# Attention in a small transformer kernel: another order of projection, scores and query products within a slot

## The chip, the cores and the metric

The kernel runs on one core of a Trainium2 chip. The metric is the time of one execution on the device in microseconds (us); of several runs the median counts. The core has five engines with a queue of instructions each: TensorE (PE in the rows, its weight loads PEld), VectorE (DVE), ScalarE (ACT), GpSimd (POOL) and SyncE (SP, here only for DMAs). They run side by side and wait for each other by semaphores.

## What is computed

The reference takes 128 sequences of 200 token ids, looks up 64-wide embeddings, runs two layers of a spectral filter with a feed-forward block, then one block of causal attention with a bias linear in distance (eight heads of 32), then a mixture of 16 experts of which two are used per token. The part that the change touches is:

```python
h = h + _L0_attn_ref(_layernorm(h, axis=-1), Wq, Wk, Wv, Wo, bo)
# inside: B, T = 128, 200; H, D = 8, 32; slope[h] = 2 ** -(h + 1)
q, k, v = (x @ Wq), (x @ Wk), (x @ Wv)            # each (B, H, T, D)
wei = einsum('bhtd,bhsd->bhts', q, k) / sqrt(D) + slope[h] * (s - t)
wei = softmax(where(s <= t, wei, -inf), axis=-1)
out = einsum('bhts,bhsd->bhtd', wei, v)
return out.reshape(B, T, H * D) @ Wo + bo
```

## The kernel before

The program is a row of stages, one after the other: embedding, twice filter and feed-forward, attention, experts. Attention works on 64 units. A unit is four tiles of 100 tokens, that is two sequences. The work on a unit is a pipeline of five stages, each a step behind the one before: in one step, unit `f` is normalized (stage 0), `n` is turned (1), `a` is projected and its row maxima are found (2), `b` gets its scores (3), `c` is weighed and goes through the output product (4). `run_steps` unrolls the first eight and the last four steps, and puts the 56 steps between into a hardware loop whose body holds four steps. Each step has eight slots `p`, one per head, and each engine has its own list of what it does in a slot. The order on an engine is the order of that list; semaphores do the rest.

The names that matter, with their lines:

- **Projection** (`project`, L1073): two matmuls of the head's combined matrix `w_a` with both parts of x (`x1` high, `x2` low, both fp16) into `g_ps`. ScalarE copies it to `gs` (L968, the high part), VectorE then writes the remainder into the lower half (L1032, the low part). In slot p this is for head p+1. There is one `g_ps`, so the next projection waits for the low part (`g_low`).
- **Query products** (`query_rows`, L1094 to L1100): six matmuls of `gs` with x into `max_ps`; VectorE takes the maxima of the blocks (L1038). There is one `max_ps`, so the next query product waits for the maximum (`max_done`).
- **Key rows** (`key_rows`, L1121 and L1124): eight matmuls, the scores of two heads into `score_ps`. ScalarE takes the exponential into `probs` (L932), GpSimd masks and adds blocks (L866, L870). The next key rows wait for the exponential (`probs_done`). Slot p handles pair p-3 of unit `b`, or in the first three slots the last pairs of unit `c`.
- **Weighing** (`weigh`, L1138 and L1144): eight heads at a time, 16 matmuls with the values and 8 that sum the weights, into `pv_ps`, four heads side by side in strips of 32 columns of the array. ScalarE inverts the sums by logarithm and exponential (`invert`, L908 and L912), VectorE multiplies (`divide`, L983).
- **Others**: `turn` (L1062) with `x1` (L925) and `x2` (L998); `values` (L1085) with `v` (L900); `turn_maxima` (L1110) with `max_rows` (L919) and a DMA from SP's queue (L883), which the first key rows of a unit wait for (`max_in`); `out_project` (L1158) with `y` (L961); `turn_back` (L1165) with the addition to x (L1044); the normalization (L942, L952, L956, L1005 to L1023). They share one PSUM tile, `misc`, one after the other.

On TensorE a slot before is: key rows; one of the others or a weighing; projection; query product. On ScalarE: exponential; others; high part. On VectorE: others; low part; block maximum.

Of the kernel before, what the change touches and what calls it, by code (L numbers as in the profile page):

```python
# [27 lines left out]
T = 100  # L28
# [7 lines left out]
PAIR = 4  # L36
# [732 lines left out]
def attention(nc, g, d):  # L769
# [3 lines left out]
    with ExitStack() as ctx:  # L773
# [72 lines left out]
        with nc.Block() as block:  # L846
# [42 lines left out]
            def _(act):  # L889
# [3 lines left out]
                def step(unit, has, later):  # L893
                    f, n, a, b, c = (unit(k) for k in range(5))

                    def values(k):
                        act.wait_ge(v_full, 2 * a.n + k + 1)
                        if later(2, 2):
                            act.wait_ge(pv_full, 2 * a.n - 3 + k)
# [14 lines left out]
                    for p in range(slots):  # L914
# [6 lines left out]
                        if p == 2 and has(1, units):  # L921
                            act.wait_ge(turned, n + 1)
                            if later(1, 4):
                                act.wait_ge(score_full, 8 * (n - 3))
                            act.activation(x1[:, n.way], misc[:, 0:PT], ACT.Copy).then_inc(x1_done, 1)  # L925
                        if key_pair(p, has):
# [17 lines left out]
                        if p == 5 and has(4, units):  # L944
                            invert(1)
                        if p == 6 and has(2, units):
                            values(1)
                        if p == 6 and has(0, units):
# [8 lines left out]
                        if p == 7 and has(4, units):  # L957
                            act.wait_ge(y_full, c + 1)
                            if later(4, 1):
                                act.wait_ge(back_full, c.n)  # L960
                            act.activation(y[:], misc[:, 0:S], ACT.Identity, bias=g.y_bias[:, 2:3]).then_inc(y_done, 1)  # L961
                        if projection(p, has):
                            stage, h = projection(p, has)
                            u = unit(stage)
                            act.wait_ge(g_full, 8 * u.n + h + 1)
                            if later(stage, 2):
                                act.wait_ge(score_full, 8 * u.n - 11 + h // 2)
                            act.activation(gs[:, u.parity, h], g_ps[:, 0:PT], ACT.Copy, scale=1.0 / WS).then_inc(g_high, 1)  # L968
# [4 lines left out]
            def _(dve):  # L973
                dve.wait_ge(placed, 2)

                def step(unit, has, later):
# [8 lines left out]

                    for p in range(slots):
                        if p == 0 and has(3, units):

# [7 lines left out]
                        if p == 2 and has(1, units):  # L996
                            dve.wait_ge(x1_done, n + 1)
                            dve.tensor_tensor(x2[:, n.way], misc[:, 0:PT], x1[:, n.way], ALU.subtract).then_inc(x2_done, 1)  # L998
                        if p == 2 and has(4, units):
                            divide(0)  # L1000
# [10 lines left out]
                        if p == 5 and has(0, units):  # L1011
# [4 lines left out]
                        if p == 6 and has(4, units):  # L1016
                            divide(1)
                        if p == 7 and has(0, units):
                            twice = [T, PAIR, 2, C - 1]
                            dve.wait_ge(rstd_done, f + 1)  # L1020
                            if later(0, 2):
                                dve.wait_ge(turned, f - 1)
                            dve.tensor_tensor(xn[:, f.parity, :, :, 0:C - 1],  # L1023
                                              bcast(centered[:, f.parity, :, 0:C - 1].unsqueeze(2), twice),
                                              bcast(rstd[:, f.parity].unsqueeze(2).unsqueeze(3), twice), ALU.mult)\
                               .then_inc(xn_done, 1)
                        if projection(p, has):
                            stage, h = projection(p, has)
                            u = unit(stage)
                            dve.wait_ge(g_high, 8 * u.n + h + 1)  # L1030
                            low = gs[C:2 * C, u.parity, h]
                            dve.scalar_tensor_tensor(out=low, in0=g_ps[C:2 * C, 0:PT], scalar=1.0 / WS, in1=low,  # L1032
                                                     op0=ALU.mult, op1=ALU.subtract).then_inc(g_low, 1)
                        if has(2, units):
# [687 lines left out]
```

## Time and profile before

| what | us |
|---|---|
| median of 3 runs | 3513.17 (3512.77 to 3514.11) |
| the profiled execution | 3514.39 |
| its span, first to last instruction | 3512.6 |

The mean granted clock of TensorE over the span is 0.926 of full speed. The page gives the busy time of each engine and the costliest groups; the timeline lists instructions in order of time. Durations of matmuls are modelled at their end, so the distance from one start to the next says more than the length of one. Attention runs from about 1043 to 2503 us.

### The profile page before, as it was taken

How to read it: one execution, taken by the hardware profiler on the slowest of the kernel's cores; microseconds unless marked ns; L12 is line 12 of the kernel's file. 1: busy time of each engine (PE TensorE's matmuls, PEld its weight loads, DVE VectorE, ACT ScalarE, POOL GpSimd, SP SyncE). 2: the span in 40 equal slices, each digit the busy share in tenths (PEclk: the TensorE clock that was granted, in tenths of full speed). 3: DMA queues.
4: the chain of work that ended last, by engine and by line, in shares of the span. 5: the costliest groups of instructions: out<-in, count | busy, mean ns of one | idle time of the engine just before them, and what ended most of it. 6: DMA issues, size and time to landing. Idle time of an engine off the chain costs nothing. (4 is left out here: it accounts for less than half of the span.)

```text
span 3512.6 us, 79964 instructions
## 1 busy us (share of the span) xinstructions
PE 2762.7 (79%) x26641; PEld 1860.3 (53%) x26641; DVE 2252.3 (64%) x4740; ACT 1538.4 (44%) x3255; POOL 1797.9 (51%) x2178
## 2 busy tenths in 40 slices
PE   1000498898878888888888888888799999999998
PEld 1000374476436666666666666666455555555555
DVE  3444317814877766666666667667477777777776
ACT  0000016613655656555555556556333333333333
POOL 5777307812863444444434444444366666666666
PEclk8555699999999999999999999999799999999999
DMA  2000010010000000000000000000266566666655
GB/s 62 18 18 18 24 44 1 0 33 19 0 0 2 2 2 2 2 2 2 2 2 2 2 2 2 2 2 2 77 223 224 215 226 225 217 222 223 221 216 197
DMA packets 98651, 241.90 MB, mean 69 GB/s; under 512 B 46856, under 2 KB 62929, under 8 KB 98454
## 3 DMA queue, kind: packets, MB, share of 16 engines
q1 hardware_dynamic: 87002, 231.46, 18.6%
q0 software_dynamic: 8192, 6.63, 1.0%
q8 instruction: 163, 2.67, 0.3%
q10 hardware_dynamic: 3260, 0.86, 0.1%
q14 instruction: 34, 0.28, 0.0%
HBM read 230.04 MB, written 8.40 MB: 68 GB/s over the span
## 5 line engine op out<-in xcount | busy, mean ns | idle before, releaser
L866 POOL TENSOR_TENSOR a_probs<-a_probs 100x200 f32<-100x200 f32 x512 | 310.9, 607 | 825.8 <-ACT a_probs L932 825.7
L1290 POOL TENSOR_TENSOR m_weighted<-m_weighted,m_gate_bc 128x400 f32<-128x400 f32 x384 | 431.3, 1129 | 403.2 <-ACT m_weighted L1375 403.2
L1032 DVE SCALAR_TENSOR_TENSOR a_gs<-a_g_ps,a_gs 64x400 f16<-64x400 f32 x512 | 295.6, 577 | 409.5 <-ACT a_gs L968 403.5
L1437 DVE SCALAR_TENSOR_TENSOR m_weighted<-m_h,moe_neg_b,m_gate_bc 128x400 f32<-128x400 f32 x640 | 392.1, 630 | 220.2 <-PE m_h L1558 217.8
L523 PE MATMUL conv<-x_stream,circulant 100*100 (+1 forms) x1024 | 224.1, 395 | 349.2 <-PEq L261 342.7
L932 ACT ACTIVATE a_probs<-a_score_ps 100x600 f32<-100x600 f32 x512 | 343.2, 670 | 327.8 <-PE a_score_ps L1124 327.8
L1558 PE MATMUL m_h<-m_xt,moe_w_pairs 64*128 64x400 f32 x2048 | 457.2, 535 | 0.5
L1375 ACT ACTIVATE m_weighted<-m_h,moe_b_sb 128x400 f32<-128x400 f32 x384 | 227.5, 592 | 443.3 <-PE m_h L1558 443.1
L1038 DVE TENSOR_REDUCE a_block_max<-a_max_ps 100x6 f32<-100x600 f32 x512 | 401.1, 783 | 16.7 <-PE a_max_ps L1100 0.8
L1577 PE MATMUL m_y_ps<-m_weighted,moe_w_sb 128*64 128x200 f32 x4096 | 399.5, 337 | 0.0
L523 PEld LDWEIGHTS conv<-x_stream,circulant 100*100 100x100 f32 x1024 | 188.8, 187 | 384.0 <-issue 349.5
L968 ACT ACTIVATE a_gs<-a_g_ps 128x400 f16<-128x400 f32 x512 | 255.6, 499 | 243.8 <-PE a_g_ps L1073 238.9
L1577 PEld LDWEIGHTS m_y_ps<-m_weighted,moe_w_sb 128*64 128x64 f32 x4096 | 277.0, 137 | 151.8 <-issue 82.8
L1121 PE MATMUL a_score_ps<-a_gs,a_x 128*100 128x200 f16 x2048 | 314.2, 254 | 47.8 <-issue 43.1
L870 POOL TENSOR_SCALAR_AFFINE_SELECT a_probs<-a_probs 100x400 f32<-100x400 f32 x512 | 307.2, 600 | 34.1 <-ACT a_probs L932 34.1
L432 POOL DMA_INDIRECT found<-in_item_emb,index x256 | 282.4, 1103 | 74.8 <-issue 69.8
L1073 PE MATMUL a_g_ps<-a_x,w_a_sb 128*128 128x400 f16 x1024 | 265.2, 341 | 64.6 <-DVE a_gs L1032 61.6
L1094 PE MATMUL a_max_ps<-a_mask,ident_ones_sb 100*100 100x200 bf16 x1024 | 177.3, 255 | 122.1 <-DVE a_block_max L1038 121.8
L1124 PE MATMUL a_score_ps<-a_gs,a_x 128*100 128x100 f16 x2048 | 263.9, 211 | 0.0
L1094 PEld LDWEIGHTS a_max_ps<-a_mask,ident_ones_sb 100*100 100x100 bf16 x1024 | 97.9, 125 | 273.5 <-issue 258.3
L1558 PEld LDWEIGHTS m_h<-m_xt,moe_w_pairs 64*128 64x128 f32 x2048 | 175.0, 186 | 114.1 <-issue 69.7
L1121 PEld LDWEIGHTS a_score_ps<-a_gs,a_x 128*100 128x100 f16 x2048 | 201.1, 128 | 52.8 <-issue 47.3
(179 smaller groups left out, 5300.3 us busy)
## 6 DMA issues: line engine op xcount, KB each, us to landing
m_gate_bc<-gate_dram SPq DMA_DIRECT2D x256, 800.0 KB, 4.1
circulant<-kernels SPq DMA_DIRECT2D x32, 312.5 KB
out<-m_result SPq DMA_DIRECT2D x64, 100.0 KB
found<-in_item_emb,index POOLq DMA_INDIRECT x256, 2.6
gate_dram<-m_gate_rows SPq DMA_DIRECT2D x64, 25.0 KB, 3.8
a_gs<-a_max_rows SPq DMA_DIRECT2D x64, 6.2 KB, 1.8
moe_w_sb<-in_w SPq DMA_DIRECT2D x1, 512.0 KB
moe_w_pairs<-in_w SPq DMA_DIRECT2D x2, 256.0 KB
```

What stands on the lines that cost most here:

```text
L432: pool.indirect_dma_start(out=found[:, u.way, j, :], out_offset=None, in_=d.item_emb, in_offset=bass.IndirectOffsetOnAxis(ap=index[:, u.wa ...
L523: mm = pe.matmul(conv[:, u.parity, k, c, :], circulant[:, u.parity, c, stay * T:(stay + 1) * T], source.rearrange("p b c -> p (b c)"), sta ...
L866: pool.tensor_tensor(blocks(j)[:, :, 3], blocks(j)[:, :, 1], blocks(j)[:, :, 2], ALU.add)\
L870: pool.affine_select(diagonal, diagonal, pattern=[[0, 2], [0, 2], [1, T]], compare_op=ALU.is_ge, fill=0.0, base=0, channel_multiplier=-1)\
L932: act.activation(probs[:, 2 * j:2 * j + 2, 0:3 * T], score_ps[:, :, 0:3 * T], ACT.Exp)\
L1032: dve.scalar_tensor_tensor(out=low, in0=g_ps[C:2 * C, 0:PT], scalar=1.0 / WS, in1=low, op0=ALU.mult, op1=ALU.subtract).then_inc(g_low, 1)
L1038: dve.tensor_reduce(block_max[:, :, p, :], max_ps[:, :, 0:3 * T].rearrange("p b (k t) -> p b k t", k=3), AX.X, ALU.max).then_inc(max_done, 1)
L1121: pe.matmul(score_ps[:, k, 0:S], x[:, u.way, of(q, 0)], gs[:, u.parity, h, both(q)], start=(part == 0), stop=False, skip_group_check=True)
L1290: pool.tensor_tensor(weighted[:, e % 8], weighted[:, e % 8], gate_bc[:, e], ALU.mult)\
L1437: dve.scalar_tensor_tensor(out=weighted[:, s % 8], in0=h_ps[:, s % 4, 0:PT], scalar=g.moe_neg_b1[:, s:s + 1], in1=gate_bc[:, s], op0=ALU.m ...
L1558: pe.matmul(h_ps[:, (first + k) % 4, 0:PT], g.moe_w1_pairs[rows, first // 2], xt[rows, b.way], start=True, stop=True).then_inc(up_full, 1)
L1577: mm = pe.matmul(y_ps[k * C:(k + 1) * C, u.parity, 0:half], g.moe_w2[:, e, :], weighted[:, e % 8, k * half:(k + 1) * half], start=False, s ...
```

## The change

Only lists of `attention` change. On TensorE a slot is now: projection; key rows; others or a weighing; query product. The weighing is issued in groups of four heads, each with its own waits and its own increment of `pv_full`, two groups one right behind the other in slots 0 and 4; the counts that others wait for are changed to match. On ScalarE the high part comes ahead of the exponential; `invert` is parted into `log_sums`, last in slots 0 and 4, and `invert`, first in slots 1 and 5. On VectorE the maximum of head p-1 stands at the head of slot p, ahead of the low part of head p+1. Some of the others move by a slot. No instruction that computes is added or taken away.

```diff
 ScalarE
-                    def invert(q):
-
-                        act.wait_ge(pv_full, 2 * c.n + q + 1)
+                    def log_sums(q):
+                        act.wait_ge(pv_full, 4 * c.n + 2 * q + 2)
                         if q or later(4, 1):
                             act.wait_ge(inv_done, 2 * c.n + q)
                         act.activation(log_sum[:], pv_ps[:, :, S:2 * S], ACT.Ln).then_inc(log_done, 1)
+
+                    def invert(q):
+
                         act.wait_ge(log_done, 2 * c.n + q + 1)
...
+                        if p in (1, 5) and has(4, units):
+                            invert(p // 4)
+                        if projection(p, has):
...
+                            act.activation(gs[:, u.parity, h], g_ps[:, 0:PT], ACT.Copy, scale=1.0 / WS).then_inc(g_high, 1)
                         if key_pair(p, has):
...
-                                act.wait_ge(pv_full, 2 * u.n - 1 + j // 4)
+                                act.wait_ge(pv_full, 4 * u.n - 3 + j // 2)
...
-                        if p == 1 and has(4, units):
-                            invert(0)
-                        if p == 3 and has(2, units):
+                        if p == 1 and has(1, units):
...
+                            act.activation(x1[:, n.way], misc[:, 0:PT], ACT.Copy).then_inc(x1_done, 1)
+                        if p == 2 and has(2, units):
                             values(0)
...
+                        if p in (0, 4) and has(4, units):
+                            log_sums(p // 4)
+                        if p == 5 and has(2, units):
                             values(1)
...
 VectorE
+                    def maxima(u, h):
+                        dve.wait_ge(max_full, 8 * u.n + h + 1)
...
                     for p in range(slots):
+                        if p == 2 and has(1, units):
+                            dve.wait_ge(x1_done, n + 1)
+                            dve.tensor_tensor(x2[:, n.way], misc[:, 0:PT], x1[:, n.way], ALU.subtract).then_inc(x2_done, 1)
                         if p == 0 and has(3, units):
+                            maxima(b, NH - 1)
...
+                        if p and has(2, units):
+                            maxima(a, p - 1)
+                        if projection(p, has):
...
+                        if p in (1, 5) and has(4, units):
+                            divide(p // 4)
...
 TensorE
-                    def weigh(q):
+                    def weigh(stage, group):
...
+                        u, q = unit(stage), group // 2
+                        if q or later(stage, 1):
+                            pe.wait_ge(heads_done, 2 * u.n + q)
+                        pe.wait_ge(v_done, 2 * u.n + q + 1)
+                        pe.wait_ge(blocks_added, 8 * u.n + 2 * group + 2)
+                        bank = group % 2
+                        heads = [(j, 4 * bank + j, 4 * group + j) for j in range(4)]
...
                     for p in range(slots):
+                        if projection(p, has):
+                            project(*projection(p, has))
                         if key_pair(p, has):
                             key_rows(*key_pair(p, has))
                         if p == 0 and has(4, units):
-                            weigh(0)
+                            weigh(4, 0)
+                            weigh(4, 1)
...
-                        if p == 3 and has(2, units):
+                        if p == 2 and has(2, units):
                             values(0)
                         if p == 4 and has(4, units):
-                            weigh(1)
+                            weigh(4, 2)
+                            weigh(4, 3)
                         if p == 5 and has(2, units):
                             values(1)
+                        if p == 6 and has(4, units):
+                            out_project()
                         if p == 7 and has(4, units):
-                            out_project()
-                        if projection(p, has):
-                            project(*projection(p, has))
+                            turn_back()
                         if has(2, units):
                             query_rows(p)
-                        if p == 7 and has(4, units):
-                            turn_back()
```

## Rows read from the trace of the kernel before

**Rows 1.** The page: busy us, share of span, instructions by engine.

```profile
PE 2762.7 (79%) x26641; PEld 1860.3 (53%) x26641; DVE 2252.3 (64%) x4740; ACT 1538.4 (44%) x3255; POOL 1797.9 (51%) x2178
```

**Rows 2.** Windows view, six rounds: busy us (instructions) by engine, clock, DMA.

```profile
1353.45:1895.56 542.11, 453.54 (x5932) 337.29 (x5930) 369.84 (x624) 320.66 (x673) 223.23 (x384) 0.97 0.01 2
```

**Rows 3.** Timeline, TensorE: projections of nine slots; start us, us, engine, line.

```profile
1806.84 0.50 PE L1073 MATMUL a_g_ps<-a_x,w_a_sb 128*128 128x400 f16 x2
...
1809.37 0.51 PE L1073 MATMUL a_g_ps<-a_x,w_a_sb 128*128 128x400 f16 x2 [0.69 <-DVE a_gs L1032]
...
1811.88 0.51 PE L1073 MATMUL a_g_ps<-a_x,w_a_sb 128*128 128x400 f16 x2
...
1815.69 0.51 PE L1073 MATMUL a_g_ps<-a_x,w_a_sb 128*128 128x400 f16 x2
...
1817.44 0.50 PE L1073 MATMUL a_g_ps<-a_x,w_a_sb 128*128 128x400 f16 x2
...
1819.89 0.34 PE L1073 MATMUL a_g_ps<-a_x,w_a_sb 128*128 128x400 f16 x1 [0.45 <-DVE a_gs L1032]
...
1822.69 0.51 PE L1073 MATMUL a_g_ps<-a_x,w_a_sb 128*128 128x400 f16 x2
...
1826.29 0.50 PE L1073 MATMUL a_g_ps<-a_x,w_a_sb 128*128 128x400 f16 x2
...
1828.00 0.51 PE L1073 MATMUL a_g_ps<-a_x,w_a_sb 128*128 128x400 f16 x2
```

**Rows 4.** Timeline and waits view, TensorE at a turn of the loop.

```profile
1799.67 0.56 PE L1121 MATMUL a_score_ps<-a_gs,a_x 128*100 128x200 f16 x2 [3.46 <-issue]
...
1804.33 0.35 PE L1110 MATMUL a_misc<-ident_sb,a_row_max 100*32 100x100 f32 x1
...
PE a_score_ps L1121 <- issue: 43.1, 13, 3.6
```

**Rows 5.** Timeline, ScalarE and VectorE: high and low part, slot 0.

```profile
1826.83 0.50 ACT L968 ACTIVATE a_gs<-a_g_ps 128x400 f16<-128x400 f32 x1 [1.70 <-PE a_g_ps L1073]
...
1827.37 0.58 DVE L1032 SCALAR_TENSOR_TENSOR a_gs<-a_g_ps,a_gs 64x400 f16<-64x400 f32 x1 [1.41 <-ACT a_gs L968]
```

**Rows 6.** Timeline, ScalarE and VectorE in slot 5.

```profile
1817.77 0.50 ACT L908 ACTIVATE a_log_sum<-a_pv_ps 128x400 f32<-128x400 f32 x1
...
1818.30 0.54 ACT L912 ACTIVATE a_inv_sum<-a_log_sum 128x400 f32<-128x400 f32 x1
...
1818.74 0.49 ACT L968 ACTIVATE a_gs<-a_g_ps 128x400 f16<-128x400 f32 x1
...
1819.26 0.58 DVE L1032 SCALAR_TENSOR_TENSOR a_gs<-a_g_ps,a_gs 64x400 f16<-64x400 f32 x1 [0.65 <-ACT a_gs L968]
```

**Rows 7.** Timeline, ScalarE and TensorE in slot 6.

```profile
1821.00 0.50 ACT L968 ACTIVATE a_gs<-a_g_ps 128x400 f16<-128x400 f32 x1
...
1821.86 0.90 PE L1158 MATMUL a_misc<-a_heads_out,w_o_sb 128*64 128x200 f32 x8
```

**Rows 8.** Timeline, VectorE in slot 2: first and last of four operations.

```profile
1809.34 0.78 DVE L1038 TENSOR_REDUCE a_block_max<-a_max_ps 100x6 f32<-100x600 f32 x1
...
1811.24 0.58 DVE L1032 SCALAR_TENSOR_TENSOR a_gs<-a_g_ps,a_gs 64x400 f16<-64x400 f32 x1
```

**Rows 9.** Timeline, TensorE: query product of slot 7 to weighing's end.

```profile
1823.07 0.34 PE L1094 MATMUL a_max_ps<-a_mask,ident_ones_sb 100*100 100x200 bf16 x2
...
1823.52 0.38 PE L1165 MATMUL a_misc<-ident_sb,a_y 128*100 128x128 f32 x2
...
1823.74 0.34 PE L1121 MATMUL a_score_ps<-a_gs,a_x 128*100 128x200 f16 x2
...
1824.36 1.23 PE L1138 MATMUL a_pv_ps<-a_probs,a_v 100*32 100x200 f32 x32
...
1826.19 0.26 PE L1110 MATMUL a_misc<-ident_sb,a_row_max 100*32 100x100 f32 x1
```

**Rows 10.** The page, DMA issues: KB each, us to landing.

```profile
a_gs<-a_max_rows SPq DMA_DIRECT2D x64, 6.2 KB, 1.8
```

More of the change, by code:

```diff
@@ L920, in step @@
                                .then_inc(max_rows_done, 1)
[L921 to L925, printed above, removed]
+                        if p in (1, 5) and has(4, units):
+                            invert(p // 4)
+                        if projection(p, has):
+                            stage, h = projection(p, has)
+                            u = unit(stage)
+                            act.wait_ge(g_full, 8 * u.n + h + 1)
+                            if later(stage, 2):
+                                act.wait_ge(score_full, 8 * u.n - 11 + h // 2)
+                            act.activation(gs[:, u.parity, h], g_ps[:, 0:PT], ACT.Copy, scale=1.0 / WS).then_inc(g_high, 1)
                         if key_pair(p, has):
@@ L943, in step @@
                                .then_inc(squared_done, 1)
-                        if p == 5 and has(4, units):
-                            invert(1)
-                        if p == 6 and has(2, units):
+                        if p in (0, 4) and has(4, units):
+                            log_sums(p // 4)
+                        if p == 5 and has(2, units):
                             values(1)
-                        if p == 6 and has(0, units):
+                        if p == 6 and has(4, units):
+                            act.wait_ge(y_full, c + 1)
+                            if later(4, 1):
+                                act.wait_ge(back_full, c.n)
+                            act.activation(y[:], misc[:, 0:S], ACT.Identity, bias=g.y_bias[:, 2:3]).then_inc(y_done, 1)
+                        if p == 7 and has(0, units):
                             act.wait_ge(squares_done, f + 1)
@@ L995, in step @@
                                .then_inc(row_max_done, 1)
[L996 to L1000, printed above, removed]
+                        if p == 1 and has(2, units) and later(2, 1):
+                            dve.wait_ge(row_max_done, 2 * a.n)
+                        if p and has(2, units):
+                            maxima(a, p - 1)
+                        if projection(p, has):
+                            stage, h = projection(p, has)
+                            u = unit(stage)
+                            dve.wait_ge(g_high, 8 * u.n + h + 1)
+                            low = gs[C:2 * C, u.parity, h]
+                            dve.scalar_tensor_tensor(out=low, in0=g_ps[C:2 * C, 0:PT], scalar=1.0 / WS, in1=low,
+                                                     op0=ALU.mult, op1=ALU.subtract).then_inc(g_low, 1)
+                        if p == 0 and has(1, units):
+                            twice = [T, PAIR, 2, C - 1]
+                            dve.wait_ge(rstd_done, n + 1)
+                            if later(1, 2):
+                                dve.wait_ge(turned, n - 1)
+                            dve.tensor_tensor(xn[:, n.parity, :, :, 0:C - 1],
+                                              bcast(centered[:, n.parity, :, 0:C - 1].unsqueeze(2), twice),
+                                              bcast(rstd[:, n.parity].unsqueeze(2).unsqueeze(3), twice), ALU.mult)\
+                               .then_inc(xn_done, 1)
+                        if p in (1, 5) and has(4, units):
+                            divide(p // 4)
                         if p == 3 and has(0, units):
@@ L1010, in step @@
                                                      scalar=-1.0 / C, in1=x, op0=ALU.mult, op1=ALU.add).then_inc(centred, 1)
-                        if p == 5 and has(0, units):
+                        if p == 6 and has(0, units):
                             dve.wait_ge(squared_done, f + 1)
@@ L1015, in step @@
                             dve.tensor_reduce(squares[:, f.parity], squared[:, f.parity], AX.X, ALU.add).then_inc(squares_done, 1)
[L1016 to L1034, printed above, removed]
-                            dve.wait_ge(max_full, 8 * a.n + p + 1)
-                            if p == 0 and later(2, 1):
-                                dve.wait_ge(row_max_done, 2 * a.n)
-                            dve.tensor_reduce(block_max[:, :, p, :],
-                                              max_ps[:, :, 0:3 * T].rearrange("p b (k t) -> p b k t", k=3),
-                                              AX.X, ALU.max).then_inc(max_done, 1)
                         if p == 7 and has(4, units):
```

36 lines of the change are left out of this document (12 added, 24 removed).

## Prediction

> **What bounds the kernel now.** I read the page first: no engine is busy for more than 79% of the span [rows 1], so waits between engines matter. The diff touches only `attention`, where 64 units of four tiles run, each in eight slots. The windows view over six rounds of the loop (four units each) gives 542.11/6 = 90.35 us a round [rows 2]. TensorE is busy there for 84%, VectorE 68%, ScalarE 59%, GpSimd 41%, so none is full. Then the order of time. One instruction marks a slot on TensorE: the projection (L1073). From one projection to the next, for slots 1 to 7 and 0, it takes 2.53, 2.51, 3.81, 1.75, 2.45, 2.80, 3.60 and 1.71 us, in all 21.16 [rows 3]. Four units would be 84.6; the other 5.7 us of a round are the loop's turn [rows 4].
>
> What sets a slot is a ring of three engines: projection, the copy of its high part on ScalarE (L968), the low part on VectorE (L1032), next projection. Each needs the one before, as there is one `g_ps`. Undisturbed it takes 1826.29 to 1828.00, 1.71 us: copy at +0.54, low part at +1.08 [rows 3, 5]. Longer slots have something standing in the ring. In slot 5 the projection starts at 1817.44, but the copy only at 1818.74, because an exponential, a logarithm and the inverse's exponential precede it in ScalarE's order: 1.30 us instead of 0.54 [rows 3, 6]. In slot 6 the copy starts 1.11 us after the projection (four activations precede it), and out_project then holds the next projection until 1822.69 [rows 3, 7]. In slot 2 VectorE is full: block maximum, second part of x, division, low part, from 1809.34 to 1811.82 without a gap, 2.48 us [rows 8]. Slots 3 and 7 hold the two weighings on TensorE, 1.8 us each [rows 9].
>
> **The change, part by part.** (1) The copy goes ahead of the exponential in each slot, and the projection ahead of the key rows. The ring is then free of that exponential. VectorE's cyclic order of low part and maximum stays (low p+1, maximum p), since the maximum is only written a slot later.
> (2) Logarithm and inverse are parted: the logarithm stands last in slots 0 and 4, behind the weighing; the inverse stands first in slots 1 and 5.
> (3) The weighing stays in slots 0 and 4, but the projection now precedes it, and both halves of a weighing are issued one behind the other, each with its own waits. After it comes the query product, and then at once a projection whose low part was made under the weighing.
> (4) Moved: values(0) and the first part of x a slot earlier, divisions a slot earlier, out_project and its copy from slot 7 to 6, squares to 6, logarithm and exponential of the variance to 7, the normalized x to slot 0 of the next step.
>
> Now each slot, by start-to-start pitches. On TensorE: projection 0.35 (estimate: 1822.69 to 1823.07, 0.38, with a pause), query product 0.45, turn_back 0.22, key rows 0.62, weighing 1.83 (1824.36 to 1826.19), turn of the maxima 0.10 [rows 3, 9], out_project 0.83 [rows 3, 7].
>
> Slot 1: the logarithm starts about 0.1 after the weighing's end (an estimate; before, it never waits for that end within a full step). It needs 0.53 and the inverse 0.44 until the next starts [rows 6]; with the row copy of the maxima between, the high-part copy starts some 0.67 after the projection, not 0.54. So 1.71 + 0.12 = 1.83.
> Slot 2: VectorE's four operations remain: 2.48. TensorE's values(0) now waits for the second part of x, in the same slot; that is made before the maximum, so it is ready at least 0.78 + 0.58 before the slot ends, and the wait is hidden. If it were not, 0.5 us.
> Slot 3: only the ring, 1.71.
> Slot 4: TensorE alone: 0.35 + 0.62 + 1.83 + 0.45 = 3.25, plus the split.
> Slot 5: logarithm 0.53 and inverse 0.44 after the weighing's end, against query product and projection (0.45 + 0.5): the copy is late by under 0.1: 1.77.
> Slot 6: 0.35 + 0.62 + 0.83 + 0.45 = 2.25, less 0.03 as the waits in the 0.62 go to weighings: 2.22. The division, now in slot 5, ends well before out_project asks for it.
> Slot 7: 1.71; turn_back lies in the ring's slack.
> Slot 0: 0.35 + 0.62 + 1.83 + 0.10 + 0.45 = 3.35, plus the split. Under these, VectorE does the last maximum (0.78), row maxima, low part (0.58) and the normalized x; each is done before it is needed.
>
> The split has no row. It adds one set of three waits per weighing. The nearest row: key rows to weighing takes 0.62, with such a set [rows 9]; eight matmuls of key rows alone can't take less than the 0.45 of the six of a query product [rows 9], so a set costs between nothing and 0.17; a gain is excluded, the matmuls being the same. I take 0.10. On such waits the Trainium skill ("Advanced Engine Details and Errata", Network/Comms) gives 50 to 100 ns for reading a semaphore from a sequencer. By that, six more waits a unit would be 0.3 to 0.6 us, an estimate, and the total 6 to 25 us above mine; no row shows waits one by one.
>
> Sum: 1.83 + 2.48 + 1.71 + 3.35 + 1.77 + 2.22 + 1.71 + 3.45 = 18.52 against 21.16, a gain of 2.64. Slots 1, 5 and 6 bring 1.96 of it, the weighing slots with their neighbours 0.65. Steps 4 to 65 of 68 hold all of projections, scores and weighing: 62 x 2.64 = 164 us. The six others I count at nothing.
>
> The turn of the loop: TensorE stops for 43.1/13 = 3.3 us [rows 4], and then runs at the lower level (1.2 GHz): key rows and weighing take 4.66 us (1799.67 to 1804.33) instead of 2.45 [rows 4, 9]. Afterwards TensorE is the sole bound of slot 0, so projection and query product (0.80) are also doubled where before part of the loss fell into a ring's slack: 3.3 + 2.2 + 0.8 = 6.3 against 5.7. That could be 0 to 1.5 a turn; I take 0.9 with the ring of slot 1, for 13 turns 12 us. The other engines' turns are hidden: VectorE's row maxima are wanted only 5 us after TensorE resumes.
>
> SP's one DMA a unit is not moved in its queue, but is behind the logarithm now: row copy, 1.8 us to land [rows 10], wanted by the key rows of slot 3, some 4.6 us after slot 1 begins. Cover about 2 us. GpSimd gets each exponential about 0.6 us later in the slot, and needs 223.23/192 = 1.16 of a slot's 1.71 or more [rows 2]; the last sum that slot 4's weighing wants is finished about 0.2 us before the first half and 1.1 us before the second half, which is the one that asks for it.
>
> 164 - 12 = 152. From the profiled execution (3514.4: span 3512.6 and 1.8 around it) that is 3362; the median lies 1.2 lower: **3361 us**.
>
> **Rivals.** *First: the logarithm still stands in the ring.* ScalarE takes its work in order, and the new wait for the weighing's end stands before the inverse and the high-part copy of slots 1 and 5. For it: the copy of slot 5 starts only when logarithm and inverse are off, though its projection is long done [rows 6]. Against it: by my sums both fit beside query product and projection, with 0.1 over. If slots 1 and 5 stay at their 2.53 and 2.45, 62 x 1.38 = 86 us go: 3447; half of it 3404. The Trainium skill ("Perfetto Trace Analysis", Tensor Engine Instruction) calls ACT a strict FIFO; by that rule everything behind the logarithm waits with it, and the trace agrees: 1.30 us from projection to copy.
> *Second, slower: the split weighing loses the overlap of its four column strips.* Four heads run side by side in strips of 32 columns; the split returns to the same PSUM region after four matmuls, not eight. If each must wait for the one before, a weighing of 1.83 could double: 2 x 1.83 x 62 = 227 us, so 3588. It turns into a loss from 1.83 + 152/124 = 3.06 us a weighing. Against it: in the old order too each strip is returned to after four.
> *Third: no change.* Were the maximum and query product the ring that binds (maximum 0.78, pause, query product, next maximum), moving the copy would bring nothing: 3513. Against it: that ring is about 1.6 us, under the 1.71 [rows 5, 9].
> *Fourth: more.* No cost for split and turn, slot 1 at 1.71: 62 x 2.95 = 183 us, 3330.
>
> **How the numbers follow.** Forecast with its size errors (3335 to 3395): 0.68. First rival (3395 to 3447): 0.17. Second: 0.06. Third: 0.04. Fourth, or better: 0.05. The range leaves out the second and third, and the worst of the first: 3330 to 3430. A measurement of this kernel can tell about 0.2% from no change, 7 us; so faster 0.90, same 0.04, slower 0.06.
>
> **What would show it.** In the profile after: four units without a turn at 18.2 to 18.9 us each; the high-part copy some 0.55 after its projection in most slots and under 0.75 in slots 1 and 5; slot 2 still 2.5 with VectorE full; weighings under 2.1 us; a turn of 6 to 7 us; TensorE busy in a unit for over 90%. Wrong if the copy of slots 1 and 5 starts after 1 us, if a weighing takes over 2.5, if TensorE stops within slots for the key rows' DMA or GpSimd's sums, or if ScalarE or VectorE hold up slot 0 at the turn.

## The result, and the profile after

The changed kernel takes 3349.81 us (median of 4, 3344.76 to 3352.19), the kernel before 3513.12 beside it: a ratio of 0.9533, 95% interval 0.9516 to 0.9549. That is 163 us less; 152 had been forecast. The page's line of busy times and five rounds of the loop (four units each) in the windows view, as in [rows 1, 2]:

```profile
PE 2737.3 (82%) x26641; PEld 1896.0 (57%) x26641; DVE 2238.3 (67%) x4740; ACT 1564.2 (47%) x3255; POOL 1804.1 (54%) x2178
...
1322.71:1723.76 401.05, 370.26 (x4946) 293.29 (x4945) 304.12 (x520) 275.19 (x562) 187.68 (x320) 0.97 0.01 2
```

A round now takes 401.05/5 = 80.2 us instead of 90.35. TensorE is busy for 92% of it instead of 84%. Nearly all of the gain lies in the attention stage. It begins and ends with ScalarE's loads of its tables; the source view gives their starts, first in the kernel before, then in the changed one:

```profile
L890 ACT ACT_TABLE_LOAD  x1: 1283/1283/1283, 1040.5 to 1040.5; - x1
...
L1365 ACT ACT_TABLE_LOAD  x1: 1283/1283/1283, 2503.6 to 2503.6; - x1
...
L890 ACT ACT_TABLE_LOAD  x1: 1283/1283/1283, 1040.0 to 1040.0; - x1
...
L1371 ACT ACT_TABLE_LOAD  x1: 1283/1283/1283, 2341.7 to 2341.7; - x1
```

So attention took 1463.1 us and takes 1301.7, 161.4 less. Its slots, by the projections on TensorE (L1073 is now L1076), for slots 1 to 7 and 0, as in [rows 3]:

```profile
1341.76 0.50 PE L1076 MATMUL a_g_ps<-a_x,w_a_sb 128*128 128x400 f16 x2
...
1343.57 0.51 PE L1076 MATMUL a_g_ps<-a_x,w_a_sb 128*128 128x400 f16 x2
...
1345.96 0.51 PE L1076 MATMUL a_g_ps<-a_x,w_a_sb 128*128 128x400 f16 x2
...
1347.75 0.51 PE L1076 MATMUL a_g_ps<-a_x,w_a_sb 128*128 128x400 f16 x2
...
1351.04 0.50 PE L1076 MATMUL a_g_ps<-a_x,w_a_sb 128*128 128x400 f16 x2
...
1352.82 0.51 PE L1076 MATMUL a_g_ps<-a_x,w_a_sb 128*128 128x400 f16 x2
...
1355.10 0.50 PE L1076 MATMUL a_g_ps<-a_x,w_a_sb 128*128 128x400 f16 x2
...
1357.34 0.51 PE L1076 MATMUL a_g_ps<-a_x,w_a_sb 128*128 128x400 f16 x2 [0.49 <-DVE a_gs L1016]
...
1360.68 0.50 PE L1076 MATMUL a_g_ps<-a_x,w_a_sb 128*128 128x400 f16 x2
```

| slot | 1 | 2 | 3 | 4 | 5 | 6 | 7 | 0 | unit |
|---|---|---|---|---|---|---|---|---|---|
| before | 2.53 | 2.51 | 3.81 | 1.75 | 2.45 | 2.80 | 3.60 | 1.71 | 21.16 |
| forecast | 1.83 | 2.48 | 1.71 | 3.35 | 1.77 | 2.22 | 1.71 | 3.45 | 18.52 |
| after | 1.81 | 2.39 | 1.79 | 3.29 | 1.78 | 2.28 | 2.24 | 3.34 | 18.92 |

Over all units of the loop without a turn the medians are the same to 0.01. One slot stands out: slot 7, 0.53 over the forecast.

**Slots 4 and 5: the logarithm.** TensorE and ScalarE from the weighing on, as in [rows 6]:

```profile
1348.72 0.72 PE L1143 MATMUL a_pv_ps<-a_probs,a_v 100*32 100x200 f32 x16
...
1350.56 0.37 PE L1097 MATMUL a_max_ps<-a_mask,ident_ones_sb 100*100 100x200 bf16 x2
...
1350.69 0.50 ACT L907 ACTIVATE a_log_sum<-a_pv_ps 128x400 f32<-128x400 f32 x1 [0.89 <-PE a_pv_ps L1148]
...
1351.23 0.54 ACT L914 ACTIVATE a_inv_sum<-a_log_sum 128x400 f32<-128x400 f32 x1
...
1351.67 0.48 ACT L931 ACTIVATE a_gs<-a_g_ps 128x400 f16<-128x400 f32 x1
```

The weighing starts at 1348.72 and the query product behind it at 1350.56: 1.84 us in two pieces, as before in one [rows 9]. The logarithm starts 0.13 after that, the inverse runs under the projection that starts at 1351.04, and the copy (L931) starts 0.63 after the projection; it was 1.30 [rows 3, 6].

**Slot 2: VectorE full**, the four operations of [rows 8], in the order division, second part of x, maximum, low part:

```profile
1343.54 0.57 DVE L985 TENSOR_TENSOR a_heads_out<-a_pv_ps,a_inv_sum 128x400 f32<-128x400 f32 x1
...
1344.04 0.56 DVE L996 TENSOR_TENSOR a_x<-a_misc,a_x 128x400 f16<-128x400 f32 x1
...
1344.52 0.77 DVE L990 TENSOR_REDUCE a_block_max<-a_max_ps 100x6 f32<-100x600 f32 x1
...
1345.32 0.58 DVE L1016 SCALAR_TENSOR_TENSOR a_gs<-a_g_ps,a_gs 64x400 f16<-64x400 f32 x1
```

From 1343.54 to 1345.90 there is no gap.

**Slot 7: what was missed.** TensorE's key rows (first and last pair of matmuls), then copy and low part; the projection is at 1355.10:

```profile
1355.44 0.33 PE L1124 MATMUL a_score_ps<-a_gs,a_x 128*100 128x200 f16 x2
...
1355.87 0.25 PE L1127 MATMUL a_score_ps<-a_gs,a_x 128*100 128x100 f16 x2
...
1356.17 0.50 ACT L931 ACTIVATE a_gs<-a_g_ps 128x400 f16<-128x400 f32 x1 [1.00 <-PE a_score_ps L1127]
...
1356.70 0.58 DVE L1016 SCALAR_TENSOR_TENSOR a_gs<-a_g_ps,a_gs 64x400 f16<-64x400 f32 x1 [0.62 <-ACT a_gs L931]
```

The copy starts 1.07 us after its projection, and the bracket says until when ScalarE was idle: the key rows' last matmul (L1127). A copy that should need only the projection waits for scores. The low part is late with it, and the next projection, that of slot 0, waits 0.49 us for it (the bracket at 1357.34 above).

**The turn of the loop**, waits view, as in [rows 4]:

```profile
PE a_g_ps L1076 <- issue: 43.1, 13, 3.6
PE a_g_ps L1076 <- DVE a_gs L1016: 23.5, 47, 0.6
```

TensorE's stop is what it was, 43.1/13 = 3.3 us. But a round is only 80.2 - 4 x 18.92 = 4.5 us longer than four units, where before it was 5.7. The second line is slot 0's wait for the low part. It stands in units without a turn only: at a turn the stop ("issue") comes in the same place and covers it.

### The profile page after: what moved, and what is told of

The parts are those of the page before. It is cut to its first block and busy times, and to the rows that moved or that the text cites. A ratio compares the mean times of both kernels' runs of the same rounds, so it can differ in the third digit from the quotient of the medians.

```text
span 3350.4 us, 80274 instructions
## 1 busy us (share of the span) xinstructions
PE 2737.3 (82%) x26641; PEld 1896.0 (57%) x26641; DVE 2238.3 (67%) x4740; ACT 1564.2 (47%) x3255; POOL 1804.1 (54%) x2178
## 5 line engine op out<-in xcount | busy, mean ns | idle before, releaser
L931 ACT ACTIVATE a_gs<-a_g_ps 128x400 f16<-128x400 f32 x512 | 256.5, 501 | 216.9 <-PE a_g_ps L1076 150.9
L938 ACT ACTIVATE a_probs<-a_score_ps 100x600 f32<-100x600 f32 x512 | 343.2, 670 | 20.4 <-PE a_score_ps L1127 11.8
L1076 PE MATMUL a_g_ps<-a_x,w_a_sb 128*128 128x400 f16 x1024 | 265.9, 342 | 78.9 <-issue 43.1
L1124 PE MATMUL a_score_ps<-a_gs,a_x 128*100 128x200 f16 x2048 | 312.0, 252 | 5.3 <-ACT a_probs L938 5.3
L1127 PE MATMUL a_score_ps<-a_gs,a_x 128*100 128x100 f16 x2048 | 262.8, 210 | 0.0
L1124 PEld LDWEIGHTS a_score_ps<-a_gs,a_x 128*100 128x100 f16 x2048 | 218.4, 128 | 67.6 <-ACT a_probs L938 5.5
L1127 PEld LDWEIGHTS a_score_ps<-a_gs,a_x 128*100 128x100 f16 x2048 | 219.2, 127 | 0.0
L1103 PE MATMUL a_max_ps<-a_x,a_gs 128*100 128x200 f16 x1024 | 197.5, 252 | 0.0
```

The source lines that it names most:

```text
L1124: pe.matmul(score_ps[:, k, 0:S], x[:, u.way, of(q, 0)], gs[:, u.parity, h, both(q)], start=(part == 0), stop=False, skip_group_check=True)
L1127: mm = pe.matmul(score_ps[:, k, S:3 * T], x[:, u.way, of(q, 1)], gs[:, u.parity, h, of(q, 1)], start=False, stop=(part == 1), skip_group_c ...
```

## The experiments

All are compared with the kernel before on the same chip; the changed kernel was run again beside `eight_steps`, `gs_div` and `all_three`. Unless another base is named, the edit is to the changed kernel. The last column is read from the traces. What a turn costs is read there too: the slots around a stop, less the same slots' medians.

| run | median us | ratio to before | unit without a turn, us |
|---|---|---|---|
| changed kernel, again | 3346.90 | 0.9529 [0.9513, 0.9545] | 18.91 |
| `key_rows_first` | 3476.54 | 0.9893 [0.9877, 0.9910] | 20.39 |
| `exponential_first` | 3644.03 | 1.0379 [1.0361, 1.0396] | 23.69 |
| `copy_first_alone` | 3755.46 | 1.0696 [1.0678, 1.0714] | 24.98 |
| `inverse_behind` | 3397.75 | 0.9677 [0.9660, 0.9693] | 19.54 |
| `weighing_whole` | 3351.11 | 0.9544 [0.9528, 0.9560] | 18.90 |
| `gs_four` | 3326.37 | 0.9473 [0.9457, 0.9489] | 18.47 |
| `division_later` | 3339.75 | 0.9504 [0.9488, 0.9519] | 18.65 |
| `eight_steps` | 3328.10 | 0.9482 [0.9466, 0.9498] | 18.89 |
| `gs_div` | 3317.80 | 0.9454 [0.9438, 0.9470] | 18.20 |
| `all_three` | 3277.96 | 0.9336 [0.9321, 0.9352] | 18.19 |

> The changed kernel unaltered, as the measure for the other three on the same chip: 3345 to 3352 us, the ratio to the kernel before 0.952 to 0.955 under every theory.

It came out so, and serves as the measure for the others.

### Which half of the reordering brings the gain

**Key rows first.**

```diff
 TensorE, in each slot
-                        if projection(p, has):
-                            project(*projection(p, has))
                         if key_pair(p, has):
                             key_rows(*key_pair(p, has))
+                        if projection(p, has):
+                            project(*projection(p, has))
```

> The changed kernel with one part undone: on TensorE the key rows stand ahead of the projection again, as before; ScalarE and VectorE keep the new order. Theory (a slot is as long as the longest of the ring projection, high part, low part, and TensorE's own sum): the query product, which follows the projection, waits for the block maximum about 0.9 us after the projection starts, and key rows and all else then stand between it and the next projection. Slots come to about 2.4, 2.5, 3.8, 1.9, 2.4, 2.8, 3.6 and 1.8 (slots 1 to 7 and 0), together 21.2 instead of 18.9: nearly all the gain gone, 3470 to 3510 us. Rival (the gain comes from ScalarE's order, TensorE's place for the projection matters little): 3350 to 3400 us.

3476.54 us, as the theory had it and not the rival; but the slots are about 2.30 us wherever there is no weighing (2.26 to 2.33), not the list expected, and the reason is another one. A slot of its timeline (key rows L1124, projection L1076, copy L931, exponential L938, next key rows):

```profile
1702.60 0.37 PE L1124 MATMUL a_score_ps<-a_gs,a_x 128*100 128x200 f16 x2 [0.45 <-ACT a_probs L938]
...
1703.17 0.50 PE L1076 MATMUL a_g_ps<-a_x,w_a_sb 128*128 128x400 f16 x2
...
1703.71 0.50 ACT L931 ACTIVATE a_gs<-a_g_ps 128x400 f16<-128x400 f32 x1 [0.77 <-PE a_g_ps L1076]
...
1704.11 0.66 ACT L938 ACTIVATE a_probs<-a_score_ps 100x600 f32<-100x600 f32 x1
...
1704.97 0.34 PE L1124 MATMUL a_score_ps<-a_gs,a_x 128*100 128x200 f16 x2
```

The expected wait of the query product for the maximum doesn't bind. The ring that binds is key rows, projection, copy, exponential, next key rows: 0.57 + 0.54 + 0.40 + 0.86 = 2.37 in this slot, 2.30 in most. The exponential, put behind the copy, has tied the key rows to the projection.

**Exponential first.**

```diff
 ScalarE, in each slot: the block of the copy (L926 to L931) goes back behind that of the exponential
```

> The changed kernel with one part undone: on ScalarE the exponential stands ahead of the copy of the high part again; TensorE keeps the projection first. Theory (ring): the copy can then start only when key rows and exponential are off, some 1.75 us after the projection instead of 0.55, so each slot without a weighing takes about 2.9 us; the two slots with a weighing stay at 3.3. A unit of 24 us, 5.3 more than the changed kernel: 3640 to 3690 us, slower than before the change. Rival (the exponential costs the ring only its own length, as the copy is short and off the path): 62 units x 6 slots x 0.2 us at most, under 3430 us.

3644.03 us, as expected, and slower than before the change. One slot (projection, exponential, copy, low part, next projection):

```profile
1703.20 0.51 PE L1076 MATMUL a_g_ps<-a_x,w_a_sb 128*128 128x400 f16 x2 [0.97 <-DVE a_gs L1016]
...
1704.28 0.67 ACT L931 ACTIVATE a_probs<-a_score_ps 100x600 f32<-100x600 f32 x1 [1.35 <-PE a_score_ps L1127]
...
1704.85 0.50 ACT L939 ACTIVATE a_gs<-a_g_ps 128x400 f16<-128x400 f32 x1
...
1705.38 0.58 DVE L1016 SCALAR_TENSOR_TENSOR a_gs<-a_g_ps,a_gs 64x400 f16<-64x400 f32 x1 [0.46 <-ACT a_gs L939]
...
1706.01 0.51 PE L1076 MATMUL a_g_ps<-a_x,w_a_sb 128*128 128x400 f16 x2 [0.33 <-DVE a_gs L1016]
```

The ring now holds key rows and exponential: the copy starts 1.65 us after the projection, and the slot takes 2.81. The change's other moves are all still in this run.

**The copy first, alone, in the kernel before.**

```diff
 kernel before, ScalarE, in each slot
+                        if projection(p, has):
...
+                            act.activation(gs[:, u.parity, h], g_ps[:, 0:PT], ACT.Copy, scale=1.0 / WS).then_inc(g_high, 1)
                         if key_pair(p, has):
...
-                        if projection(p, has):
...
-                            act.activation(gs[:, u.parity, h], g_ps[:, 0:PT], ACT.Copy, scale=1.0 / WS).then_inc(g_high, 1)
```

> The kernel before with one part of the change alone: on ScalarE the copy of the high part stands ahead of the exponential (and of max_rows and the first part of x); all other orders are those of before. Theory (from the run with the key rows first: then a ring of key rows, projection, copy and exponential binds, 2.30 us a slot, as the next key rows wait for the exponential): a unit of about 20.4 instead of 21.1, some 34 us less than before, 3470 to 3490 us. Rival (the gain of that run came from the other moves, the inverse and the weighing's place): 3505 us or more.

The copy passes the exponential and what stood between the two; the row copy of the maxima (slot 1) and the first part of x (slot 2) stay ahead of it, other than the text above says. Theory and rival were both wrong: 3755.46 us, 245 more than before. Its timeline around a weighing (key rows L1121, weighing L1138, projection L1073, copy L932, exponential L939, next key rows):

```profile
1729.66 0.37 PE L1121 MATMUL a_score_ps<-a_gs,a_x 128*100 128x200 f16 x2 [0.48 <-ACT a_probs L939]
...
1730.36 1.23 PE L1138 MATMUL a_pv_ps<-a_probs,a_v 100*32 100x200 f32 x32
...
1732.19 0.51 PE L1073 MATMUL a_g_ps<-a_x,w_a_sb 128*128 128x400 f16 x2
...
1732.74 0.50 ACT L932 ACTIVATE a_gs<-a_g_ps 128x400 f16<-128x400 f32 x1 [2.65 <-PE a_g_ps L1073]
...
1733.14 0.66 ACT L939 ACTIVATE a_probs<-a_score_ps 100x600 f32<-100x600 f32 x1
...
1733.86 0.37 PE L1121 MATMUL a_score_ps<-a_gs,a_x 128*100 128x200 f16 x2 [0.71 <-ACT a_probs L939]
```

The ring is the one just seen, but in the order of before the weighing stands between key rows and projection, and so in the ring: 4.20 us from key rows to key rows. I had carried over the 2.30 of a kernel that has the projection ahead of the weighing. So in the kernel before, the copy first costs 245 us by itself. In the changed kernel, where the weighing stands behind the projection, the copy first without the projection ahead of the key rows still gives 34 us of the 163 (`key_rows_first`); with the projection first but the copy behind the exponential it is 133 us slower than before (`exponential_first`). Most of the gain needs both. The projection first alone in the kernel before was not run, nor were the other moves (values, out_project, the divisions) one by one, so what each of these is worth is not shown.

### The new waits

**The inverse behind the exponential.**

```diff
 ScalarE
-                        if p in (1, 5) and has(4, units):
-                            invert(p // 4)
                         if projection(p, has):
...
                                .then_inc(probs_done, 1)
+                        if p in (1, 5) and has(4, units):
+                            invert(p // 4)
```

> The changed kernel with the inverse in slots 1 and 5 behind the exponential instead of ahead of the copy; the logarithm stays where the change puts it. Theory (the inverse costs the ring about 0.1 us ahead of the copy, as it falls under query product and projection; behind the exponential it comes 1.1 us later, and VectorE, whose division stands ahead of slot 2's other work, waits for it): slot 1 some 0.1 shorter, slot 2 some 0.45 longer, together 62 x 0.35 = 22 us more than the changed kernel, 3362 to 3375 us. Rival of the prediction (logarithm and inverse stand in the ring): taking the inverse out gains up to 62 x 2 x 0.5 us: 3290 to 3340 us.

3397.75 us, 51 more than the changed kernel run again, so the rival of the prediction falls: ahead of the copy the inverse takes next to nothing from the ring (slot 1 gets 0.02 shorter without it). The size was missed: slot 2 grew by 0.43 as expected, but slot 6 by 0.21 too; 62 units make 40 us of that, and in its trace the thirteen turns cost 63.5 us instead of 54.7. VectorE waits for the inverse, here in its waits view (total, times, longest); the changed kernel has no such row:

```profile
DVE a_heads_out L985 <- ACT a_inv_sum L914: 57.4, 114, 0.5
```

**The weighing in one piece.**

```diff
 TensorE (and the counts of pv_full on ScalarE)
-                            weigh(4, 0)
-                            weigh(4, 1)
+                            weigh(0)
...
-                            weigh(4, 2)
-                            weigh(4, 3)
+                            weigh(1)
```

> The changed kernel with each weighing of eight heads in one piece again, with one set of waits and one increment. Theory (from the trace of the changed kernel: 1.83 us from the weighing's start to what follows, as before, so the second set of waits costs nothing): as the changed kernel, 3343 to 3353 us. Rival (the prediction's term: 0.10 us per weighing, 62 x 2 x 0.10 = 12 us): 3332 to 3340 us.

3351.11 us, no less than with the split (3349.81 and 3346.90): the split costs nothing that this can measure. The weighing of slot 4 and the query product behind it:

```profile
1703.43 1.23 PE L1141 MATMUL a_pv_ps<-a_probs,a_v 100*32 100x200 f32 x32
...
1705.27 0.37 PE L1097 MATMUL a_max_ps<-a_mask,ident_ones_sb 100*100 100x200 bf16 x2
```

1.84 us, as in two pieces.

### What is late next

**Four buffers of gs.**

```diff
-        gs = sb("gs", [2 * C, 2, NH, PT], F16)
+        gs = sb("gs", [2 * C, 4, NH, PT], F16)
...
-                            if later(stage, 2):
-                                act.wait_ge(score_full, 8 * u.n - 11 + h // 2)
-                            act.activation(gs[:, u.parity, h], ...
+                            if later(stage, 4):
+                                act.wait_ge(score_full, 8 * u.n - 27 + h // 2)
+                            act.activation(gs[:, u.way, h], ...
```

> The changed kernel with four buffers of gs instead of two, and the copy's wait for the scores of the unit that had the buffer relaxed to match. In the changed kernel slot 7 takes 2.24 us, where 1.71 had been forecast; its copy starts 1.07 us after the projection. Theory: that copy, of head 0 of the next unit, goes into a buffer which the key rows of the same slot still read, and those now come after the projection, so it waits for them. With four buffers slot 7 takes 1.7 to 1.8 and the time is 62 x 0.5 = 31 us less than 3350: 3315 to 3325 us. Rival (ScalarE is late there for another reason, the copy of the output rows or the exponential): 3345 to 3355 us.

The projection of a slot 7 and its copy:

```profile
1698.53 0.50 PE L1076 MATMUL a_g_ps<-a_x,w_a_sb 128*128 128x400 f16 x2
...
1699.15 0.50 ACT L931 ACTIVATE a_gs<-a_g_ps 128x400 f16<-128x400 f32 x1 [0.55 <-PE a_g_ps L1076]
```

0.62 us instead of 1.07, waiting for the projection (L1076), and slot 7 is 1.79 instead of 2.24. The ratio falls by 0.0060 to 0.0056 against the two runs of the changed kernel, 20 to 21 us: the mechanism is shown. The 0.45 of a unit without a turn, times 62, would be 28. But at a turn the stop had covered the wait that is now gone: beyond its stop, a turn with 3.4 us at 1.2 GHz costs 1.62 us here and 1.15 in the changed kernel. Thirteen times 0.47 is 6 us, which leaves 22.

**The lighter slot 2.**

```diff
 VectorE: division of slot 1 to slot 3, second part of x behind the maximum of slot 2, sums and centering from slot 3 to 4
 ScalarE: square from slot 4 to 5, values(0) from slot 2 to 3; TensorE: values(0) from slot 2 to 3
```

> The changed kernel with slot 2's load on VectorE made lighter: the first division goes to slot 3, sums and centering from slot 3 to 4, the square on ScalarE to slot 5, values(0) to slot 3, and the second part of x stands behind the maximum of slot 2. Theory (slot 2, 2.39 us, is VectorE's sum of four operations, and nothing else): slot 2 falls to about 1.95, slot 3 rises from 1.79 to about 1.9, so 62 x 0.33 = 20 us less: 3325 to 3335 us. Rival (slot 2 waits on TensorE for the second part of x, or slot 3 takes what slot 2 gives): 3345 to 3355 us.

0.9504, 9 to 10 us less than the changed kernel, half of what was expected (the two intervals still touch; the slots say it more firmly). Slot 3 stays at 1.80, so it doesn't give back. But slot 2 stops at 2.12 instead of 1.95:

```profile
1579.38 0.78 DVE L990 TENSOR_REDUCE a_block_max<-a_max_ps 100x6 f32<-100x600 f32 x1
...
1580.19 0.57 DVE L1010 TENSOR_TENSOR a_x<-a_misc,a_x 128x400 f16<-128x400 f32 x1
...
1580.80 0.58 DVE L1016 SCALAR_TENSOR_TENSOR a_gs<-a_g_ps,a_gs 64x400 f16<-64x400 f32 x1
...
1581.43 0.51 PE L1076 MATMUL a_g_ps<-a_x,w_a_sb 128*128 128x400 f16 x2 [0.51 <-DVE a_gs L1016]
```

Three operations remain, 2.0 us from the maximum's start to low part's end, and the maximum can't start before 1579.38, 0.06 after the projection, as the query product ahead of it ends only at 1579.34. The 0.27 that a unit gains would make 16 us; in this trace the thirteen turns cost 60.6 us, where the changed kernel's two traces have 57.2 and 54.7.

**Eight steps in the loop's body.**

```diff
-                run_steps(pe, units + 4, 8, units, step, ways=4)      # and the same on the other engines
+                run_steps(pe, units + 4, 8, units, step, ways=8)
```

The buffers are still taken in turn by four.

> The changed kernel with eight steps instead of four in the body of attention's loop, so that it turns 6 times instead of 13 between its first and last round; nothing else. Theory (a turn costs what five rounds of the changed kernel show, 80.2 us against four units of 18.9, some 4.6 us, and it comes with the turn): 7 x 4.6 = 32 us less, 3315 to 3322 us. Rival (TensorE stops because its instructions have to be fetched, so that a body twice as long stops as often, or the other engines' longer lists stop too): 3345 us or more, with 12 or more stops of over 3 us in the trace.

TensorE's stops in the waits view (13 in the changed kernel):

```profile
PE a_g_ps L1076 <- issue: 19.9, 6, 3.8
```

Six stops of 3.3 us for thirteen: the stop comes with the turn and not with the length of the body, so the rival falls. What TensorE does in it (a fetch of instructions at the jump back, say) no row shows. The time fell by 19 us, not 32, though. What follows a stop decides how dear it is. Two rounds of the changed kernel, run again, in the windows view (length, busy times, granted clock), each from the end of one stop to the end of the next:

```profile
1475.69:1553.82 78.13, 72.34 (x989) 57.54 (x989) 60.88 (x104) 54.92 (x112) 37.81 (x64) 1.00 0.01 2
...
1631.96:1713.36 81.40, 75.01 (x988) 59.22 (x989) 60.80 (x104) 55.05 (x112) 37.48 (x64) 0.96 0.01 2
```

After the stop that begins the first round the clock stays at 2.4 GHz, and the round is 78.13 - 75.64 = 2.5 us longer than four units (4 x 18.91). After the other's stop TensorE runs at 1.2 GHz for 5.8 us, and it is 81.40 - 75.64 = 5.8 us longer. By the granted clock behind each stop, the time at 1.2 GHz is 4.6 us a turn before the change (the clock fell in all of 13 turns), 3.3 and 2.9 in the two traces of the changed kernel (in 10 and 9 of 13), and 4.5 with eight steps (in 5 of 6). Fewer turns were had, but each was dearer: six cost 29.7 us, 4.9 each, where thirteen cost 57.2 and 54.7, 4.4 and 4.2 each. That is 25 to 27 us of the 32; the longer body loses another 2 (0.28 in the middle of each), and the rest down to the 19 of the medians lies within the 8 us between the fastest and the slowest of the changed kernel's four runs.

**Together.**

> The changed kernel with four buffers of gs and the lighter slot 2 together. Theory (each slot has its own bound, so the gains add): slots of 1.8, 2.12, 1.8, 3.28, 1.79, 2.27, 1.79 and 3.34 us, together 18.2, and 21 + 10 = 31 us less than the changed kernel run beside it: 3314 to 3322 us. Rival (they lean on the same slack, and one eats the other): no better than four buffers alone, 3325 us.

> Four buffers of gs, the lighter slot 2, and eight steps in the loop's body. Theory (the three are independent): the sum of the three single gains, 21 + 10 + 32 us less than the changed kernel: 3283 to 3292 us. Rival (the stops come with the length of the list, not with the turn): as four buffers and the lighter slot 2 alone, 3314 to 3322 us.

`gs_div` gives 18.20 a unit, the sum of the single slots, and 3317.80 us, 29 less than the changed kernel beside it. `all_three` gives 3277.96 us, 69 less, some 6 more than the expectation's best, and 6.6% less than the kernel before. Its slots make 62 x 0.72 = 45 us of that; its six turns cost 28.8 us, 26 less than the thirteen of the changed kernel. The expectation had 31 for the slots, from the medians of the single runs, where thirteen stops take back 6 us of what the buffers bring, and 32 for the turns. In its trace all six turns are at 1.2 GHz for 3.4 us; four of the six with eight steps alone are there for 5.5 to 6.1. Which turns get the one or the other isn't settled.

## Why the prediction was right, and where it was not

**The ring and its occupants.** Right. Slots 1, 5 and 6 bring 0.72 + 0.67 + 0.52 = 1.91 of the unit's 2.24 us; 1.96 had been forecast for them. The forecast of slots 1 to 6 and 0 is within 0.11 each. That the copy and the projection have to move together for most of the gain is shown by the three runs that have one without the other; the prediction said that the ring is then free of the exponential, and didn't see that either half alone makes a ring of 2.30 us or more instead of 1.71.

**"Slot 7: 1.71; turn_back lies in the ring's slack."** The step that failed. The copy has a second wait, for the scores of the unit that had its buffer of `gs` (`score_full`, 8n - 11 + h/2). For head 0 of the next unit that asks for the fifth pair of key rows, which stands in this same slot. Before, key rows came ahead of the projection and covered that wait; now they come behind. The prediction listed what each move passes, but not that the key rows, moved behind the projection, release a buffer that the projection's copy writes. It cost 0.53 us a unit over the forecast, 62 x 0.53 = 33 us; four buffers take 0.45 of it off. What the loop's stops cover of that is counted at the turns below.

**"The split has no row ... I take 0.10."** It measures nothing (1.84 us either way, 3351 against 3347). That is 62 x 2 x 0.10 = 12 us on the other side. The Trainium skill ("Advanced Engine Details and Errata", Network/Comms) gives 50 to 100 ns for reading a semaphore from a sequencer; six of them would have made it dearer still, 0.3 to 0.6 us a unit, an estimate. The measurement decides, and here six more waits a unit cost nothing that shows.

**The turn, "43.1/13 = 3.3 us" and "6.3 against 5.7".** The stop was right to 0.1, the clock's part was not. I took one turn of before, with 6.2 us at 1.2 GHz, for all of them; seven of the thirteen had only 3.4. So I forecast 12 us more for 13 turns. A round is 4.5 us over four units instead of 5.7 [rows 2, 3], so 13 x 1.2 = 16 us less: 28 us on the good side. The time at the lower clock, 3.3 instead of 4.6 us a turn, is about half of the 16: within the changed kernel each us at 1.2 GHz costs 0.46 us, so 1.3 x 0.46 = 0.6 us a turn. The other half is there at equal time at 1.2 GHz too: a turn with 3.4 us at 1.2 GHz costs 1.82 us beyond its stop before and 1.15 after. Most of that difference comes of slot 7's new wait. The stop now stands ahead of the projection of slot 0, which in other units waits 0.49 us for the low part; before, it stood ahead of key rows that waited for nothing [rows 9]. With four buffers this wait is gone, and the 1.15 becomes 1.62. So the turns paid back 13 x 0.47 = 6 us of the 33 that slot 7 cost; the last 0.2 a turn stays open.

**The sum.** 62 x (21.16 - 18.92) = 139, plus 16 from the turns, makes 155 of the 161; the rest is in the steps at both ends, which I had counted at nothing (from the last copy of the row maxima to the end of attention: 32.8 us before, 28.5 after). So the total came out 11 us off because a miss of 33 us in one slot stood against one of 28 in the turns and 12 in the split: that closeness was luck. The range would have held without it: with slot 7 as it is and the rest as forecast it would have been some 3394.

**The rivals.** The logarithm doesn't stand in the ring: in slots 1 and 5 the copy starts 0.62 and 0.64 us after the projection (medians of the loop), in slot 3 with no logarithm 0.63. ScalarE still takes logarithm, inverse and copy in their order (1350.69, 1351.23 and 1351.67). That agrees with the strict order of the Trainium skill that the prediction named ("Perfetto Trace Analysis", Tensor Engine Instruction). But what waits behind the logarithm isn't wanted yet. The split weighing keeps the overlap of its strips: 1.84 us, as in one piece. The ring of maximum and query product is no bound at 1.79. And more than forecast was to be had only with another buffer.

## What to carry to other kernels

Where several engines pass one buffer round, write down the ring for the order as it will be, with all its waits, those for a buffer's release among them: an instruction moved behind another may have been the cover of a wait that no row shows. Two moves that shorten a ring together can bring little, or cost time, one without the other, so try them together before one is dropped. A wait can hide behind a stop: what a mend gains is then less than the wait times the units. When a slot has shrunk, its next bound is read from the same view: here a second pair of buffers, a lighter VectorE slot and a longer loop body gave another 69 us.

## What the runs showed of the hardware

In the changed kernel a turn of the hardware loop stops TensorE for 3.3 us, with four steps in the body as with eight (43.1/13 and 19.9/6). After such a stop the granted clock is at times unchanged: in three and four of 13 turns of the changed kernel's two traces it stayed at 2.4 GHz, after stops of 3.0 to 3.5 us; before the change it fell to 1.2 GHz in all 13, after stops of 3.0 to 3.6 us. That TensorE was busier ahead of the stop can't be the whole reason, since with four buffers, where it is busier still (98% of a stretch without a turn, against 96% in the changed kernel and 86% before), the clock fell in all 13. Why it falls at some turns and not at others stays open. Where it fell in the changed kernel, each us at 1.2 GHz cost 0.46 us of time (26 turns of two traces).
